# Layer masks by way of TensorE, softmax biases on ScalarE, and new engine orders in a decoder layer

### What is the reference?

```python
# attention: only the diagonal of the softmax is used
K, Q = x1 @ WK, x1 @ WQ                         # x1 = layernorm(x)
s = triu(K @ Q.T / 8); s = where(s == 0, finfo.min, s)
v = diag(softmax(s)) * (x1 @ WV_down)           # per head
x = x + x1 + mean over heads of (v @ WV_up)
# cross: one weight matrix per token, chosen by its layer number
x = x + einsum('bsd,sod->bso', layernorm(x), ctx[layer_idx])
# FFN: fake FP4 quantization of input, weights and hidden, blocks of 16
xq = quant(layernorm(x), s_in)
hidden = silu(xq @ quant(gate).T) * (xq @ quant(up).T)
x = x + quant(hidden, s_in_down) @ quant(down).T
```

### Which lines change?

1. The layer numbers come as two more columns of `x` (one for each half, one number for each partition) instead of a load of their own. GpSimd clips them in four steps of 128x2, TensorE spreads them over all partitions by a matmul with the identity, and one VectorE step compares them with the numbers 0..7 and writes all eight masks.
2. The softmax bias (row minimum times a constant) is made by ScalarE; VectorE made it before.
3. For the hidden values, rounding and clipping are parted from the multiplication by the block scale; both stay on VectorE, in a new order.
4. The lists of all five engines are in a new order, the loads too.

```diff
-        layer_no = sb("layer_no", [P, 3, S])
+        layer_no = sb("layer_no", [P, 3, HALVES])
+        layer_ids = sb("layer_ids", [P, L])
-        x_all = sb("x_all", [P, HALVES * E + 2])
+        x_all = sb("x_all", [P, HALVES * E + 2 + HALVES])
+        layers_in = x_all[:, HALVES * E + 2:HALVES * E + 2 + HALVES].bitcast(I32)
+        layers_ps = bank[5][:, 0:S]
 # SyncE
             load_x()
+            load_gate_up(0)
             load_wkq(0)
-            load_gate_up(0)
             load_gate_up(1)
             load_wkq(1)
+            load_wkq(3)
             load_wkq(2)
+            load_down()
+            load_ctx(1)
             load_wv()
-            load_layers()
-            load_down()
-            load_wkq(3)
-            transpose_weights(0)
-            load_ctx(1)
             load_wo()
             load_ctx(0)
             transpose_weights(2)
+            transpose_weights(1)
             transpose_weights(4)
+            transpose_weights(0)
             transpose_weights(3)
-            transpose_weights(1)
             transpose_weights(5)
 # GpSimd
             def find_layers():
-                pool.wait_ge(layers_in_done, 16)
-                pool_step(nc.gpsimd.tensor_copy(layer_no[:, 0], layers_in[:].bitcast(I32)))
+                pool.wait_ge(x_in_done, 16)
+                pool_step(nc.gpsimd.tensor_copy(layer_no[:, 0], layers_in))
...
-            def mask_layers(l):
-                for i in (l, l + 1):
-                    nc.gpsimd.tensor_scalar(layer_mask[:, i], layer_no[:, 0], float(i), None, ALU.is_equal).then_inc(masks_ready, 1)
+            find_layers()
+            rstd(0, 0)
             rstd(0, 1)
-            rstd(0, 0)
+            attention_residual()
             product(0)
-            find_layers()
             product(1)
             product(2)
-            mask_layers(0)
             product(3)
-            attention_residual()
             weight_round(0, 0)
...
             tokens_of_layer(1, 3)
-            weight_round(4, 0)
             tokens_of_layer(1, 4)
             tokens_of_layer(1, 5)
             tokens_of_layer(1, 6)
+            weight_round(4, 0)
+            weight_round(4, 1)
+            rstd(1, 0)
             tokens_of_layer(1, 7)
 # ScalarE
+            def bias(half, m):
+                at = SCORES.index((half, m))
+                act.wait_ge(min_ready, 2 * at + 2)
+                n = (4, 8)[half]
+                nc.scalar.mul(row_bias[:, half, n * m:n * m + n], row_min[:, half, n * m:n * m + n], EXP_SCALE).then_inc(bias_ready, 1)
 # TensorE
+            def spread_layers():
+                pe.wait_ge(layers_found, 1)
+                for h in range(HALVES):
+                    nc.tensor.matmul(layers_ps[:, half_rows(h)], layer_no[:, 0, h:h + 1].to_broadcast([P, P]), ident[:], start=True, stop=True).then_inc(layers_spread, 1)
+            spread_layers()
             transpose_tokens(0)
             transpose_tokens(1)
             project(0)
             project(1)
+            project(2)
             spread_maxima(0)
+            spread_maxima(1)
             diagonal(0)
-            spread_maxima(1)
-            project(2)
             project(3)
...
 # VectorE
-                dve.wait_ge(min_ready, 2 * at + 2)
-                n = (4, 8)[half]
-                nc.vector.tensor_scalar(row_bias[:, half, n * m:n * m + n], row_min[:, half, n * m:n * m + n], EXP_SCALE, None, ALU.mult).then_inc(bias_ready, 1)
+            def layer_masks():
+                dve.wait_ge(layers_spread, HALVES)
+                nc.vector.tensor_tensor(layer_mask[:], layers_ps.unsqueeze(1).to_broadcast([P, L, S]), layer_ids[:].unsqueeze(2).to_broadcast([P, L, S]),
+                                        ALU.is_equal).then_inc(masks_ready, 1)
+            layer_numbers()
             first_moments()
-            input_scales()
+            layer_masks()
             normalise(1)
             normalise(0)
+            input_scales()
...
             weight_quotients(1)
+            softmax(1, 0)
             weight_amax(2)
-            softmax(1, 0)
+            weight_quotients(2)
             softmax(0, 0)
-            weight_finish(0)
-            weight_quotients(2)
             softmax(0, 1)
-            weight_finish(1)
             softmax(1, 1)
             weight_quotients(3)
             weight_max(2, 1)
+            softmax(0, 2)
             copy_diagonal()
             shift_diagonal(1)
-            softmax(0, 2)
             attention_weights(1)
             weight_scales(2, 1)
             scale_values(1, 0)
+            weight_quotients(4)
+            scale_values(1, 1)
             softmax(0, 3)
-            scale_values(1, 1)
+            add_attention(1)
             shift_diagonal(0)
-            weight_quotients(4)
+            weight_finish(0)
             attention_weights(0)
-            add_attention(1)
+            weight_finish(1)
             scale_values(0, 0)
-            weight_finish(2)
             output_scales()
-            weight_quotients(5)
             scale_values(0, 1)
+            weight_finish(2)
             add_attention(0)
             weight_finish(3)
+            weight_quotients(5)
             add_cross(1)
```

More of the change, by code:

```diff
@@ L35, with decoder_layer @@
 SCORES = [(1, 0), (0, 0), (0, 1), (1, 1), (0, 2), (0, 3)]
-def decoder_layer(nc, x, layers, ctx_t, wkq, wv_down, wv_up, gate_w, up_w, down_w, out):
+def decoder_layer(nc, x, ctx_t, wkq, wv_down, wv_up, gate_w, up_w, down_w, out):
     S, E = out.shape
@@ L67, in decoder_layer @@
         ffn_raw = sb("ffn_raw", [P, 3, I * E // P])
-        layers_in = sb("layers_in", [P, S])
         ident = sb("ident", [P, P])
@@ L153, in decoder_layer @@
         down_ps = {FIRST: bank[6][:, 0:E], SECOND: bank[7][:, 0:E]}
-        x_in_done, layers_in_done = sem("x_in_done"), sem("layers_in_done")
+        x_in_done = sem("x_in_done")
         wkq_in = [sem(f"wkq_in{g}") for g in range(GROUPS)]
@@ L170, in decoder_layer @@
         layer_step = sem("layer_step")
-        masks_ready = sem("masks_ready")
+        layers_found, layers_spread, masks_ready = sem("layers_found"), sem("layers_spread"), sem("masks_ready")
         unscaled = sem("unscaled")
@@ L205, in decoder_layer @@
         h_m_full = [sem(f"h{h}_m_full") for h in range(HALVES)]
-        hq_done = [sem(f"hq{h}_done") for h in range(HALVES)]
+        hq_done = [[sem(f"hq{h}_done{j}") for j in range(2)] for h in range(HALVES)]
+        h_clipped = [sem(f"h{h}_clipped") for h in range(HALVES)]
         hqT_full = [sem(f"hqT{h}_full") for h in range(HALVES)]
@@ L276, in load_down @@
                 sp.dma_start(ffn_raw[:, 2].rearrange("p (c i) -> p c i", i=I), down_w).then_inc(w_in[2], 16)
-            def load_layers():
-                sp.dma_start(layers_in[:], layers).then_inc(layers_in_done, 16)
             def load_wv():
@@ L355, in find_layers @@
             def find_layers():
-                pool.wait_ge(layers_in_done, 16)
-                pool_step(nc.gpsimd.tensor_copy(layer_no[:, 0], layers_in[:].bitcast(I32)))
+                pool.wait_ge(x_in_done, 16)
+                pool_step(nc.gpsimd.tensor_copy(layer_no[:, 0], layers_in))
                 pool_step(nc.gpsimd.tensor_scalar(layer_no[:, 1], layer_no[:, 0], 0.0, float(L), ALU.is_lt, ALU.mult))
                 pool_step(nc.gpsimd.tensor_tensor(layer_no[:, 2], layer_no[:, 0], layer_no[:, 1], ALU.add))
-                pool_step(nc.gpsimd.tensor_scalar(layer_no[:, 0], layer_no[:, 2], 0.0, float(L - 1), ALU.max, ALU.min))
-            def mask_layers(l):
-                for i in (l, l + 1):
-                    nc.gpsimd.tensor_scalar(layer_mask[:, i], layer_no[:, 0], float(i), None, ALU.is_equal).then_inc(masks_ready, 1)
+                nc.gpsimd.tensor_scalar(layer_no[:, 0], layer_no[:, 2], 0.0, float(L - 1), ALU.max, ALU.min).then_inc(layers_found, 1)
             def tokens_of_layer(h, l):
                 pool.wait_ge(xn2T_ready[h], 1)
-                pool.wait_ge(masks_ready, l + 1)
+                pool.wait_ge(masks_ready, 1)
                 nc.gpsimd.tensor_tensor(xm[h][:, l], xn2T[:, h], layer_mask[:, l, half_rows(h)].unsqueeze(1).to_broadcast([P, EC, P]), ALU.mult).then_inc(xm_ready[h], 1)
             def attention_residual():
+                pool.wait_ge(xn_ready[0][0], 1)
                 pool.wait_ge(xn_ready[0][1], 1)
@@ L413, in _ @@
             product(4)
+            weight_round(1, 0)
             product(5)
-            weight_round(1, 0)
             product(6)
             weight_round(1, 1)
-            mask_layers(2)
-            mask_layers(4)
             product(7)
@@ L423, in _ @@
             weight_round(3, 0)
-            mask_layers(6)
             weight_round(3, 1)
@@ L439, in _ @@
             tokens_of_layer(0, 3)
-            weight_round(4, 1)
+            tokens_of_layer(0, 4)
+            tokens_of_layer(0, 5)
             rstd(2, 1)
             scale_input(1)
-            tokens_of_layer(0, 4)
```

(121 more changed lines are left out.)

### What does the profiler show before the change?

One profiled execution on the slowest core, in us unless ns is written; L12 is line 12 of the kernel. 1 busy time (PEld: TensorE's weight loads), 2 busy tenths in 40 slices (PEclk: granted clock), 3 DMA queues, 4 the chain that ended last, 5 costly groups with the idle time before them and its releaser, 6 DMA issues.

```text
span 122.7 us, 1341 instructions; the slowest of 8 cores (119.8 to 122.7 us)
## 1 busy us (share of the span) xinstructions
PE 81.1 (66%) x400; PEld 60.3 (49%) x400; DVE 97.9 (80%) x197; ACT 54.2 (44%) x127; POOL 67.6 (55%) x83
## 2 busy tenths in 40 slices
PE   4867219999997891599566797998666075010571
PEld 4855218868786580467344666786542021010340
DVE  0516988999999959599999993926978999999961
ACT  4013000369789895639798640100017376031330
POOL 5302000999999999990049999999912008600000
PEclk9999955899999999657999999999999955555577
DMA  3999899800000999900000040000590000004002
GB/s 85 217 286 288 315 350 329 297 19 0 0 3 3 155 347 296 296 24 0 0 0 0 0 86 0 0 0 0 115 146 0 0 0 0 3 0 86 0 7 78
DMA packets 8503, 11.75 MB, mean 96 GB/s; under 512 B 6576, under 2 KB 6960, under 8 KB 7600
## 3 DMA queue, kind: packets, MB, share of 16 engines
q1 hardware_dynamic: 8496, 11.67, 34.7%
HBM read 9.83 MB, written 0.26 MB: 82 GB/s over the span
## 4 chain that ended last, share of the span: by engine, by line
POOL 43%; DVE 16%; DMA 13%; PE 9%; issue 9%; ACT 3%; SPq 3%; POOLq 0%; DVEq 0%
DMA layers_in<-layers 13%; POOL T L371 10%; POOL w_y L388 8%; POOL ffn_raw L390 7%; POOL kq_prod L381 6%; POOL layer_mask L365 6%; PE bank L606 4%; DVE bank L1039 2%; PE bank L761 2%; DVE h_s L1040 2%; DVE bank L951 2%; DVE kq L977 2%; DVE bank L976 1%; PE bank L643 1%; POOL ln_rstd L339 1%
## 5 line engine op out<-in xcount | busy, mean ns | idle before, releaser
L388 POOL TENSOR_TENSOR w_y<-w_y,w_m 128x512 f32<-128x512 f32 x12 | 14.3, 1192 | 15.4 <-ACT w_m L506 15.3
L606 PE MATMUL bank<-xnT,wkq_raw 128*128 128x256 f32 x64 | 16.8, 419 | 0.7 <-ACT xnT L465 0.7
L714 PE MATMUL bank<-ctx_sb,T 128*128 128x256 f32 x64 | 14.6, 381 | 1.5 <-POOL T L371 1.4
L390 POOL TENSOR_TENSOR ffn_raw<-w_y,w_m 128x512 bf16<-128x512 f32 x12 | 14.8, 1232 | 0.9
L483 ACT ACTIVATE T<-T,row_bias 128x128 f32<-128x128 f32 (+1 forms) x32 | 14.2, 446 | 2.5 <-DVE row_bias L889 2.5
L606 PEld LDWEIGHTS bank<-xnT,wkq_raw 128*128 128x128 f32 x64 | 13.3, 214 | 2.9 <-ACT xnT L465 0.9
L899 DVE TENSOR_REDUCE w_s<-ffn_raw 128x128 f32<-128x2048 f32 x3 | 10.9, 3639 | 3.6 <-DMA ffn_raw<-gate_w 3.6
L714 PEld LDWEIGHTS bank<-ctx_sb,T 128*128 128x128 f32 x64 | 11.9, 190 | 3.7 <-issue 2.2
L371 POOL TENSOR_TENSOR T<-xn2T,layer_mask 128x256 f32<-128x256 f32 x16 | 12.0, 783 | 0.0
L469 ACT ACTIVATE kq<-bank 128x512 f32<-128x512 f32 x8 | 4.7, 591 | 15.6 <-PE bank L606 15.6
L381 POOL TENSOR_TENSOR kq_prod<-kq 128x256 f32<-128x256 f32 x8 | 8.6, 1079 | 4.7 <-ACT kq L469 4.5
(11 more groups left out here) (128 smaller groups left out, 172.9 us busy)
## 6 DMA issues: line engine op xcount, KB each, us to landing
wkq_raw<-wkq SPq DMA_DIRECT2D x4, 512.0 KB, 13.5
ctx_sb<-ctx_t SPq DMA_DIRECT2D x2, 1024.0 KB, 9.6
ffn_raw<-gate_w SPq DMA_DIRECT2D x1, 1024.0 KB, 8.5
ffn_raw<-up_w SPq DMA_DIRECT2D x1, 1024.0 KB, 11.8
wv_raw<-wv_down SPq DMA_DIRECT2D x1, 1024.0 KB, 16.0
ffn_raw<-down_w SPq DMA_DIRECT2D x1, 1024.0 KB, 18.8
wo_sb<-wv_up SPq DMA_DIRECT2D x1, 1024.0 KB, 9.5
x_all<-x SPq DMA_DIRECT2D x1, 257.0 KB, 3.0
```

The lines of the kernel that those rows point to most:

```text
L388: nc.gpsimd.tensor_tensor(w_y[:, w % 2, piece(g)], w_y[:, w % 2, piece(g)], w_m[:, w % 2, piece(g)], ALU.add).then_inc(w_sum, 1)
L390: nc.gpsimd.tensor_tensor(wq4(n, f)[:, piece(g)], w_y[:, w % 2, piece(g)], w_m[:, w % 2, piece(g)], ALU.subtract).then_inc(w_rounded, 1)
L606: m = nc.tensor.matmul(dst, w[:, c], xnT[:, c], start=(c == 0), stop=(c == EC - 1))
L714: m = nc.tensor.matmul(y_ps[h], xm[h][:, l, c], ctx_sb[:, l, c], start=(l == 0 and c == 0), stop=(l == L - 1 and c == EC - 1))
```

### How long did it take before?

| what | value |
|---|---|
| median of 3 runs | 124.52 us (124.2 to 125.05) |
| the profiled execution, its own time | 124.52 us |
| its span on the slowest core (core 7) | 122.7 us |
| spans of the 8 cores | 119.8 to 122.7 us |
| mean granted clock of TensorE, by core | 0.834 to 0.868 |
| busy: VectorE / TensorE matmul / GpSimd / ScalarE | 97.9 / 81.1 / 67.6 / 54.2 us |
| DMA read from HBM | 9.83 MB |

### What happened to the run time?

Change in run time: -4.8%.

The changed kernel takes 118.22 us (median of 4 runs, 118.0 to 119.65), the kernel before 124.69 us beside it (124.2 to 125.05). The ratio is 0.952, with a 95% interval of 0.943 to 0.962: faster by 4.8%. A later set gave 118.07 against 125.06 us, ratio 0.943 (0.936 to 0.951). A ratio leaves out the executions in which the cores of one die ran long at a lower granted clock, so it can differ a little from the quotient of the medians.

The account below looks back on a forecast made before the run. The prediction took VectorE to set the pace from about 14 us on. From 124.5 us it took 3.5 us of stalls and 1.5 us of bias steps, giving 119.5 us, with a range of 116.3 to 123.6 us.

Parts of the forecast that it names:

- its two terms: The sum's two savings: 3.5 us of VectorE stalls coming back, and 1.5 us of bias steps leaving VectorE.
- VectorE sets the pace from 14 us on, and GpSimd mostly waits or runs beside it: From the up weights' row maximum at 13.97 us, VectorE works almost without a gap to 75 us; others mostly wait.
- Half of 7.0 us of stalls comes back, 3.5 us: Four VectorE stalls, 7.0 us together; lighter GpSimd and weight finishing moved behind attention should win back half, 3.5 us.
- The biases bring 1.5 us: Six softmax bias steps leave VectorE; one shown took 0.60 us, all together were estimated at 1.5 us.
- The masks: GpSimd loses eight mask steps; two of them, 2.20 us, stand between two weight roundings just ahead of the per-layer products.
- VectorE's start stays at 13.97 us: Loading gate first helps little: the second reduction still needs the up weights, whose place in bytes is unchanged.
- The mask step costs VectorE little, with 3.6 us as bound: New VectorE step, 2,048 elements per partition, bounded by a like reduction's 3.56 to 3.60 us, inside the gate-weight wait.
- The strongest other way, a late first normalisation that starves the softmax: Mask step delays projections and scores up to 3 us, ScalarE's biases hold exponentials: 125.9 us; slower by over 1%, chance 0.10.
- The last part keeps its time: From the hidden products on, the kernel keeps its steps and its time.

### Why was the prediction right, and what it missed?

Direction and range were right, and the forecast was near: 119.5 us, with 118.22 us measured against 124.69 us before. The engine it named as the one that sets the pace was the wrong one for the kernel before, and neither of its two terms covers the masks and the wait on GpSimd, where a large part of the time was won. That the sum came within 1.3 us is in part luck.

The main cause of the outcome is that both ways to the first token product got shorter, so that it starts at 61.3 instead of 69.0 us in the median core. The first way is GpSimd's own list. Before, it waited 9.84 us for the load of the layer numbers (slowest core), made the masks, and ended its fourth weight rounding late; it was the later of the two ways, by 1.2 to 1.6 us on all eight cores. The second is VectorE's list, which went from its first weight quotient to its first attention output in 40.8 us before and 32.7 us after; now it is the later way. Each was put back alone, on the changed kernel. With two weight-finishing steps back between the softmax parts on VectorE the kernel took 0.975 of the time before, and the token products started at 65.3 us. With the masks back on GpSimd it took 0.971, and they started at 64.2 us, though the attention output was only 1.1 us later. The changed kernel takes 0.952 (0.943 in a second set). So either alone loses 40 to 70% of the gain, the lower figure by the ratios and the higher by the spans of the median core, and the parts don't simply add up. With masks and biases both put back and only the new orders kept, the kernel took 0.968: more than half of the gain by that ratio, about a third (2.2 of 6.0 to 6.3 us) by the span of the median core.

Point by point:

- **VectorE sets the pace from 14 us on, and GpSimd mostly waits or runs beside it: not so in the kernel before.** GpSimd has 43% of the chain that ended last there, VectorE 16%, and the load of the layer numbers 13%. In the changed kernel VectorE has 32% and GpSimd 21%. Two finishing steps put back ahead of the attention output, 2.0 and 2.5 us of VectorE's time, then made that output 4.1 us later and the median core 4.0 to 4.3 us slower. The statement fits the kernel after the change better than the one it was made about.
- **Half of 7.0 us of stalls comes back, 3.5 us: near.** The slowest core before had four stalls (1.24 us for rounded weights, 1.49 us for the diagonal, 2.09 us for the attention output, 2.18 us for the cross product); the first is there on two of the eight cores only. The slowest core after has waits of 0.77 us (exponentials), 0.47 us (values), 0.80 us (attention output) and 2.17 us (cross product), 4.2 us together, so 2.8 us came back. On six of the eight cores the wait for the cross product is 1.4 us.
- **The biases bring 1.5 us: not settled in time.** With the biases alone back on VectorE the first attention output came 1.3 us later and the first hidden product 1.6 us later, but its runs spread over 3 us (118.92 to 121.96 us), and only the one of 118.92 us had all cores at the same clock. With the masks on GpSimd the biases counted for nothing, 0.971 without and 0.968 with them on VectorE.
- **The masks: this is the term that was mis-sized.** The prediction named the two masks that stood inside the fourth weight rounding, 2.20 us, and gave them no term of their own in the sum. Put back, the masks cost 2 to 3% by the ratios and 4.1 to 4.4 us in the median core. The larger part wasn't those two but the four masks ahead of the last product of the diagonal: with them that product started at 45.64 instead of 42.30 us, and by way of the diagonal on VectorE, TensorE's last values and ScalarE's squares GpSimd's own rounding at 56.76 instead of 53.49 us, behind a wait that looks like slack. With all eight masks on GpSimd but placed in its waits, four behind the fourth product and four behind the third rounding, the median core was only 0.8 us slower than the changed kernel, and the slowest, which the clock held back, brought the time to 121.44 against 118.07 us. The share of the masks is somewhat blurred by the clock: with the masks in their old places TensorE's granted clock from 40 to 50 us was 0.78 to 0.85 on seven cores, 1.00 on all eight in the changed kernel.
- **The load of the layer numbers isn't in the prediction at all.** Before, GpSimd waited 6.8 to 9.8 us for it, and the chain of every core ran through it. With only the new orders kept that wait was gone. What it was worth by itself no run shows.
- **VectorE's start stays at 13.97 us: right by the letter, not in effect.** The second reduction started at 13.66 us, but VectorE then waited 2.46 instead of 0.89 us for the maxima on the slowest cores, and the first quotient started at 26.25 instead of 24.70 us. In the median core the maxima came at 19.8 instead of 18.7 us. With the masks back on GpSimd and the same order, a third projection ahead of the spread, they came at 18.7 us: so about 1.1 us of this is the mask step, which holds back the first normalisation and with it the projections. The prediction overlooked this loss.
- **The mask step costs VectorE little, with 3.6 us as bound: right for the step, but not free.** It took 2.29 us, inside the wait for the first weights, and cost the 1.1 us just named. The Trainium skill, "VectorE: DVE Perf Modes", section on the TRN2 errata, gives (N + 151) / 0.96 ns for an fp32 `tensor_tensor` add; for N = 2048 that is 2291 ns. The trace agrees, with 2291 to 2293 ns on the eight cores, for a comparison with one operand in PSUM and a bf16 output.
- **The strongest other way, a late first normalisation that starves the softmax: its first half came true.** Normalisation started at 9.03 instead of 5.60 us. It cost the 1.1 us at the maxima, but the scores were there when VectorE reached them at 28.53 us, without a wait, since VectorE still spent 15 us on the weights first.
- **The last part keeps its time: right.** From the first hidden product to the last output it is 25.1 us before and 24.9 us after in the median core, in spite of its new order.

### What carries over to other kernels?

In a kernel of strictly ordered lists, an engine's idle time is no free room until the chain that ends it has been followed: here GpSimd waited 5.7 us for its fourth rounding in the kernel with the masks put back, and its own masks before that wait were what made it late, through three other engines. Where two engines' lists meet at one step, look for the later one first: the kernel before kept VectorE busy almost all the time, yet GpSimd's list was 1.2 to 1.6 us later at the step that counted. Work that nobody needs soon (here the finishing of weights) belongs behind the step that starts the next stage, where it fills waits instead of making them. And with eight cores the slowest one is the metric, so a change has to be read in more cores than one.

### What did the hardware show beside this?

The granted clock of TensorE differs between cores that run the same instructions at nearly the same time. In the kernel with the masks placed in GpSimd's waits, the stretch of 50 to 60 us had 0.66 to 1.00 of full speed by core, means over stretches that change between the two levels (1.2 and 2.4 GHz), and the core at 0.72 took 6.27 us for 16 matmuls of 128x256 that took 3.96 us in the changed kernel at 1.00. In the same execution the cores at 1.00 took 3.69 to 4.09 us for them and those at 0.83 took 5.12 to 5.38 us. On the two lowest cores (0.72 and 0.66) TensorE had waited 2.05 and 2.04 us some steps ahead, on the other six 0.77 to 1.20 us; the wait just ahead was the same 1.8 us on seven of the eight. The changed kernel had a wait of 1.61 us at the first of these places and kept 1.00, so no limit can be read from it.

A VectorE step with two SBUF inputs and a GpSimd step slow each other down. The quotient of 128x1024 took 1.22 us in the kernel before at 48.68 us, no longer than with GpSimd idle, and the GpSimd product that started behind it 1.66 us (0.73 us elsewhere). In the changed kernel, next to GpSimd's rounding, both got longer again:

```profile
53.52 2.21 DVE L987 TENSOR_TENSOR w_y<-ffn_raw,w_s 128x1024 f32<-128x1024 f32 x1
```

The rounding step beside it took 2.02 us, 1.16 us elsewhere. The Trainium skill, "SBUF — State Buffer", section "Who interferes with whom", says that a VectorE instruction with two SBUF inputs contends with a GpSimd instruction that reads SBUF, one blocking the other until it's done; the two longer times side by side agree with that.
